# Loading the mixed spectrum rows one partition at a time, part of them from ScalarE's queue

**Trace summary.** One profiled execution on the slowest core, in us unless ns is written; L12 is line 12 of the kernel. 1 busy time (PEld: TensorE's weight loads), 2 busy tenths in 40 slices (PEclk: granted clock), 3 DMA queues, 4 the chain that ended last, 5 costly groups with the idle time before them and its releaser, 6 DMA issues. The chain is left out here.

```text
span 1915.2 us, 99347 instructions
## 1 busy us (share of the span) xinstructions
PE 1685.8 (88%) x44176; PEld 991.8 (52%) x44176; DVE 1113.1 (58%) x1907; ACT 698.3 (36%) x903; POOL 90.8 (5%) x76
## 2 busy tenths in 40 slices
PE   8889999988999999889999999999999477777777
PEld 6766666675555555645555573333333254535353
DVE  5367777754777777467777753333333346464645
ACT  2223333322333333223232324555555234343434
POOL 0000000000000000000000000000000103040404
PEclk9899999989999999899999999999999768586858
DMA  7045545424777776267777623333333200000000
GB/s 229 16 145 168 168 164 171 161 102 139 264 257 258 264 260 236 85 229 257 255 255 257 245 104 112 122 121 122 122 121 117 63 1 12 0 11 0 5 0 5
DMA packets 123764, 269.26 MB, mean 141 GB/s; under 512 B 21149, under 2 KB 71902, under 8 KB 123550
## 3 DMA queue, kind: packets, MB, share of 16 engines
q1 hardware_dynamic: 93358, 159.84, 24.5%
q10 hardware_dynamic: 30320, 108.17, 16.4%
HBM read 138.99 MB, written 102.76 MB: 126 GB/s over the span
## 5 line engine op out<-in xcount | busy, mean ns | idle before, releaser
L518 ACT ACTIVATE b_buf<-ps 128x1024 f32<-128x1024 f32 x256 | 261.6, 1022 | 588.5 <-PE ps L399 588.5
L621 DVE STREAM_TRANSPOSE u_sb<-ps 128x1024 f32<-128x1024 f32 x256 | 312.6, 1221 | 153.3 <-PE ps L362 153.3
L639 DVE STREAM_TRANSPOSE y_sb<-ps 128x512 f32<-128x512 f32 x378 | 248.4, 696 | 252.6 <-PE ps L414 252.6
L399 PEld LDWEIGHTS ps<-consts,u_sb 64*64 64x64 f32 x16384 | 272.2, 136 | 125.9 <-issue 125.9
L399 PE MATMUL ps<-consts,u_sb 64*64 64x64 f32 x16384 | 298.3, 222 | 12.8 <-issue 6.4
L362 PE MATMUL ps<-tt,consts 64*64 64x256 f32 (+1 forms) x2048 | 221.7, 451 | 24.5 <-DMA tt<-mixed 15.8
L629 DVE STREAM_TRANSPOSE x_turned_g<-b_buf 128x512 f32<-128x512 f32 x384 | 242.3, 670 | 0.0
L388 PE MATMUL ps<-x_in,conv_sb 64*64 64x512 f32 x1536 | 208.7, 610 | 24.4 <-DMA x_in<-x_pixels 18.2
L414 PE MATMUL ps<-x_turned_g,consts 32*64 32x256 f32 x6144 | 220.1, 392 | 3.3 <-issue 1.6
L414 PEld LDWEIGHTS ps<-x_turned_g,consts 32*64 32x64 f32 x6144 | 116.4, 132 | 126.4 <-issue 107.7
L424 PEld LDWEIGHTS ps<-consts,y_sb 128*32 128x32 f32 x7560 | 88.8, 112 | 118.3 <-DVE y_sb L639 92.2
(11 more groups left out here) (145 smaller groups left out, 1354.4 us busy)
## 6 DMA issues: line engine op xcount, KB each, us to landing
x_pixels<-b_buf ACTq DMA_DIRECT2D x192, 512.0 KB, 5.8
x_in<-x_pixels SPq DMA_DIRECT2D x192, 512.0 KB, 8.4
mixw<-in_mix_w SPq DMA_DIRECT2D x150, 128.0 KB, 8.3
tt<-mixed SPq DMA_DIRECT2D x256, 60.0 KB
tt<-mixed SPq DMA_DIRECT2D x256, 40.0 KB
mixw<-in_mix_w ACTq DMA_DIRECT2D x10, 640.0 KB, 4.0
x_in<-in_x_cols SPq DMA_DIRECT2D x64, 64.0 KB, 3.6
x_a<-in_x_rows SPq DMA_DIRECT2D x16, 192.0 KB, 3.7
```

The lines of the kernel that those rows point to most:

```text
L399: last = mm(x_ps[x * 64:(x + 1) * 64, y, t * 64:(t + 1) * 64], u_sb[y * 64:(y + 1) * 64, t * 128 + x * 64:t * 128 + (x + 1) * 64], inv_h[y ...
L518: act.activation(b_buf[u][:, :], x_f, ACT.Gelu).then_inc(act_b, 1)
L621: dve.transpose(u_sb[:, :].rearrange("p (x o b) -> p o x b", o=C, b=2), u_ps.rearrange("p k (n o q) -> p o (k n) q", o=C, q=4)).then_inc(d ...
L639: last = dve.transpose(y_to[:, :].rearrange("p (k c q) -> p c k q", c=C, q=4)[:, n * 16:(n + 1) * 16], ps[:, banks + 4 * n:banks + 2 + 4 * ...
```

**Starting point.**

- median of 3 runs: 1909.31 us (1906.46 to 1914.95)
- the profiled execution's time, and its span: 1916.98 us, 1915.2 us
- TensorE busy: 1685.8 us, 88% of the span
- VectorE, ScalarE busy: 1113.1 us (58%), 698.3 us (36%)
- granted TensorE clock, whole span: 0.925 of full speed
- middle layers' passes, 440 to 820 us: TensorE busy, DMA share, clock: 344.18 of 380.00 us, 0.64, 0.98
- the same, 870 to 1220 us: 323.84 of 350.00 us, 0.59, 0.98
- last layer, 1260 to 1580 us: 279.48 of 320.00 us, 0.28, 0.90
- median landing of x_in in the last layer (1280 to 1480 us): 3.5 us

**Computes.**

```python
M1 = M2 = 20
def spectral_conv(x, w):
    x_ft = jnp.fft.rfft2(x, norm='ortho')
    out = jnp.einsum('bixy,ioxy->boxy', x_ft[:, :, :M1, :M2], w)   # the mixing
    out_ft = jnp.zeros((B, 32, H, W // 2 + 1)).at[:, :, :M1, :M2].set(out)
    return jnp.fft.irfft2(out_ft, s=(H, W), norm='ortho')
for sw, cw, cb in layers:                                # 4 layers
    x1 = spectral_conv(x, sw)
    x2 = jnp.einsum('bchw,oc->bohw', x, cw) + cb
    x = gelu(x1 + x2)
```

**Change tried.** The transfer of two source partitions becomes two transfers of one source partition each, so that an image takes four in place of two. In layers 1 and 2 the two odd ones of images 3 to 63 are issued by ScalarE, behind its store of the pixels, and ScalarE's loop over the images is written out there. SyncE issues all others. The semaphore that counts them goes by 64 for each image in place of 32.

```diff
                 def load_tt(i, part, rows, n):
-                    sp.dma_start(tt[i % 2][rows:rows + 2 * MODES, 0:n],
-                                 mixed[i:i + GI + 1:GI, :, part, :].rearrange("r k a c -> r k (a c)")).then_inc(ld_tt[i % 2], 16)
+                    for r in range(2):
+                        sp.dma_start(tt[i % 2][rows + r * MODES:rows + (r + 1) * MODES, 0:n],
+                                     mixed[r * GI + i:r * GI + i + 1, :, part, :].rearrange("r k a c -> r k (a c)")).then_inc(ld_tt[i % 2], 16)
...
                         load_tt(i + 3, EVEN, 0, 384)
-                        load_tt(i + 3, ODD, 64, 256)
+                        if layer in (FIRST, LAST):
+                            load_tt(i + 3, ODD, 64, 256)
...
-                pe.wait_ge(ld_tt[u], loads * 32)
+                pe.wait_ge(ld_tt[u], loads * 64)
...
+            def load_odd(i, v):
+                after(act, pe_u, v + 2)
+                for r in range(2):
+                    act.dma_start(tt[i % 2][64 + r * MODES:64 + (r + 1) * MODES, 0:256],
+                                  mixed[r * GI + i:r * GI + i + 1, :, ODD, :].rearrange("r k a c -> r k (a c)")).then_inc(ld_tt[i % 2], 16)
...
                     act.dma_start(x_dram[ds(i, 1)].rearrange("i p f -> p (i f)"), b_buf[u][:, :]).then_inc(st_x[u], 16)
+                    if layer != FIRST and not at(i, *range(GI - 3, GI)):
+                        load_odd(i + 3, v)
...
                 if layer < LAST:
-                    image_loop(act, layer_pass, UNROLL[layer])
+                    if layer == FIRST:
+                        image_loop(act, layer_pass, UNROLL[layer])
+                    else:
+                        for i in range(GI):
+                            layer_pass(i, i // 2, i % 2)
```

**After the run.** Run time went down by 0.61%.

| | median us | runs | ratio to before, 95% interval |
|---|---|---|---|
| before | 1905.73 | 7 | |
| changed | 1895.73 (1892.08 to 1900.27) | 7 | 0.9939 (0.9918 to 0.9961) |

The change made the kernel 10.0 us faster, 0.6%. The forecast was 25 us, to 1884 us, with a range of 1873 to 1900 us.

A forecast was written before the change was run, and what follows sets the result against it. The prediction took nearly always busy TensorE to bound the per-image pass, with loads costing time only where it waits. From 1909.3 us it took off 29 for waits and added 4 for issues and odd rows: about 1884 us, range 1873 to 1900.

The forecast's parts named there:

- The waits for `x_in` and `tt` in the steady passes go: Mostly middle layers: of TensorE's waits, 18.2 us for x_in and 15.8 us for tt, some 29 us can go.
- The `tt` term: TensorE's 15.8 us of waiting for tt at L362 goes, except about 5 us at the layers' first tiles.
- a few DMA engines carry more than their share: Second middle layer: x_in takes 8.7 us to land with engines about 64% busy; mixed rows read from two partitions are suspected.
- Issuing costs little: Per-image pass: two tt transfers took 1.08 us of SyncE; ScalarE has room for two more at 0.54 us each.
- Layer 0 has that room too: Layer 0 and the last: SyncE issues about 1.1 us more per pass and has room for it.
- Each layer's start pays one issue more: Start of each layer: one more issue, 0.54 us, 2 us in all.
- odd rows behind the store: An allowance of 2 us more for odd rows queued behind the store.
- The sum, 25 us: Whole kernel: 1909.3 - 29 + 4 = about 1884 us, range 1873 to 1900.
- Slower: Whole kernel: the outcome that the change makes it slower, chance 0.07.

**Why the prediction was right, and where it was too high.**

The main cause: copying one source partition per transfer puts more packets of the mixed rows in flight at once, in the last layer six to nine where it was two, and the mixed rows are then no longer late. Before, the inverse transform along the width (inverse_w), which reads them, started 1.27 to 1.31 us after the transform ahead of it; now it starts 1.01 us after, which is worth some 35 us over the 126 passes of the two middle layers. But four such transfers a pass fill the queue that issues them, so the gain appears only when two queues share the issuing, and part of it is paid back there. The numbers: in the middle layers' passes the traces got 28.5 us shorter; all four issued by SyncE gave a ratio of 1.0017 (SyncE left with 5.3 us of waiting in 190, from 107.9); the odd ones moved to ScalarE without the split gave 1.0063; both together gave 0.9939, and 0.9906 in a second set of runs.

- **The waits for `x_in` and `tt` in the steady passes go, 29 us (18.2 for `x_in`, the rest for `tt`).** The total came close: the middle layers' first-to-last GELU time fell from 624.6 to 596.1 us, by the means of two traces each. But its two parts were both off, and that they cancelled is luck. The listed waits for `x_in` went, yet the convolution starts 0.07 us later in a pass than before (about 9 us in the two layers lost, not 18 gained), since it now waits for the GELU. The `tt` term was put at some 11 us from the list of waits; measured from start to start it was some 35 us, as most of the delay had only used up the overlap of one transform with the next and was not listed as a wait.
- **The reason: a few DMA engines carry more than their share.** That transfers of one partition would mend it was the author's estimate. The overlap of the packets fits (two in flight before, six to nine after), and so does the kernel with only the odd transfers moved, where the lateness went from `x_in` to `tt` (54.1 us of waits, 95 times). On how many DMA engines a transfer runs, before or after, no run shows. Two readings behind it were loose. The prediction called the mean engine 64% busy in the second middle layer; its window has 0.59 (0.64 is that of the first), and in the passes with all loads, 870 to 1060 us, it is 0.73. And the last layer is not without stores: it stores the head's output.
- **Issuing costs little: 0.54 us each, with room on both engines.** This step failed. It took the price from the two-partition transfer. A one-partition transfer, with half the rows, took at least 0.71 us on SyncE. On ScalarE it took a median of 0.77 us over both middle layers (0.88 us from 870 to 1060 us), but over 1 us in 112 of 244 cases, and a pair took 2.95 us in one pass. SyncE's issue of `x_in` grew from 0.33 us to a median of 1.07 us over both layers (1.67 us from 870 to 1060 us). ScalarE then starts the GELU late, and TensorE waited 20.8 us for it at the convolution, in the place of the 18.2 us that it had waited for `x_in`. With one of the two odd transfers given back to SyncE the GELU was on time again, and the kernel took 1882.9 us, a ratio of 0.9838.
- **Layer 0 has that room too, no cost.** Mis-sized: SyncE's slack there fell from about 145 us to 12, and the layer took 2.7 us longer. With the two-partition transfers put back in layers 0 and 3 the kernel took 1887.4 us where the changed one took 1891.0, though the intervals overlap. The last layer did keep its 332 us.
- **Each layer's start pays one issue more, 2 us in all.** 3.4 us in the traces; the first wait for `tt` grew from 1.7 to 2.5 us. The 2 us more that the sum allowed for odd rows behind the store did not show as waits for `tt`.
- **The sum, 25 us.** The traces' own sum is near: 1911.0 to 1888.5 us by the means of two, 22.5 us. The timed medians say 10.0 and 19.3 us: the sum was 15 and 6 us too high. Part of the gap is which executions were traced: the first of before took 1916.98 us, longer than each of its seven timed runs and 11.3 us above their median, and both of the changed kernel were the fastest of theirs, 3.6 and 2.5 us below. Which stage takes the rest in the slower executions stays open, as none of them was traced.

Slower, to which the forecast gave 0.07, did not come about: up to ten packets of the mixed rows were in flight at once in the last layer, and a pass of the middle layers took 4.72 us where it had taken 4.94 to 4.99. What the forecast did not weigh was the issuing queues filling up, which the split on SyncE alone brought to the very time of before.

**What to carry to other kernels.**

When a load lands late although the mean DMA engine is a quarter idle (a share of 0.73 here), look at how many source partitions one copy in its queue reads: with two of them this copy kept two packets in flight (for 87% of the time of its 1.5 KB packets in the last layer), and with one transfer for each partition six to nine (76%). Measure what a late load costs from start to start of the steps that read it, and not from the list of waits alone: here `tt` cost some 35 us where the list had 11. Price the extra issues from the new shape and not from the old one, add them up per pass on each issuing queue, and place them where the queue still waits for something; once a queue's own waits reach zero (5.3 us of 190 here), it is the bound, and it delays what stands behind it. That was the load of `x_in` on SyncE; on ScalarE it was the GELU, which the issues held up although that queue was not full.

**What was not expected of the hardware.**

The transfers of one partition keep the DMA engines busier for the same bytes. Two views of 1280 to 1440 us in the last layer, where nothing else differs: the columns are the window and its length, then PE, PEld, DVE, ACT and POOL busy, granted clock, DMA share, GB/s; first the kernel before (second trace), then the changed one.

```profile
1280.00:1440.00 160.00, 160.00 (x3132) 63.66 (x3132) 60.60 (x61) 94.22 (x90) 0.00 (x0) 1.00 0.37 122
```

```profile
1280.00:1440.00 160.00, 160.00 (x3134) 63.54 (x3128) 60.26 (x61) 95.05 (x92) 0.00 (x0) 1.00 0.53 123
```

The share went from 0.37 to 0.53 at 122 and 123 GB/s. All of it is in the packets of the mixed rows, which took longer each: the 1.5 KB ones a median of 280 ns where they had taken 65 ns, the 1 KB ones 128 ns for 46. Why is not shown. It cost nothing here, since `x_in` still landed in 3.4 us (3.5 before) and TensorE was busy for all of the 160 us in both, but in the middle layers (870 to 1060 us) the share stood at 0.86, from 0.74.

The other surprise is the issue itself: from 870 to 1060 us some single `tt` issues took up to 2.8 us on SyncE (in the kernel where it issues all four) and 3.2 us on ScalarE (in the changed one), and where a long `tt` issue of ScalarE overlapped a long issue of SyncE in the changed kernel's middle layers (both over 1 us), the two ended within 0.2 us of each other in 69 of 106 cases. SyncE's issue of `x_in` was long (a median of 1.67 us) only where ScalarE issued a pair, and 0.42 us where ScalarE issued one or none. But with SyncE issuing all four and ScalarE none, 102 of its 508 `tt` issues in the middle layers still took over 1 us. What holds them up was not taken apart.
